# A GRU, attention and expert kernel: the reset gate summed from a kept and a fresh part, with its neighbours reordered

## The chip, the cores and the metric

The kernel runs on one core of one Trainium2 chip. The metric is the device time of one execution in microseconds. The core has a matrix engine (PE), whose weight loads are listed apart (PEld), a vector engine (DVE), a scalar engine (ACT), a general engine (POOL) and a queueing engine (SP). Each works through its own list of instructions in order, and semaphores order them against each other. DMA transfers go out on a queue of SP (q1) and on one of ACT (q10).

## What is computed

The input `x` holds 32 sequences of 32 tokens with 256 numbers each. Cut to what matters, the reference is:

```
def cell(h, x):                       # 32 steps, one behind the other
    i_r, i_z, i_n = split(x @ W_ih + b_ih)
    h_r, h_z, h_n = split(h @ W_hh + b_hh)
    r, z = sigmoid(i_r + h_r), sigmoid(i_z + h_z)
    n = tanh(i_n + r * h_n)
    return (1 - z) * n + z * h
hs  = scan(cell, cond, x)             # (32, 32, 256)
x   = x + attention(hs)               # 32 heads of 64, rotary positions, causal softmax, output weights
y   = conv(x, cond) + b               # causal, depthwise, 32 taps
out = x + top2_of_8_experts(y)        # silu(y w1) * (y w2) w3, weighted by the router
```

## The kernel before

The kernel is written by hand: every engine has one program, its order is the order of the code, and every wait is written out. It has five stages: the loads and a warm-up of PE, the recurrence (32 steps), a hand-ordered start of the attention (groups 0 and 1), a loop over the other groups of heads, and the convolution and the experts.

The recurrence keeps 128 partitions by 64 columns: four blocks of 64 channels stand on the partitions, each with the 32 sequences. One step on PE is `gru_inputs` (biases and the products of the step's input for the gates R and N) and `gru_state` (bias and input of the gate Z, and then the products of the old state for R, N and Z, 16 small products each). ACT takes the tanh of R (L694), of Z (L696) and of the candidate (L698). DVE multiplies and adds: L896 and L899 make the candidate's sum, L902 the kept half of the old state (`kept`, z times h), L907 `fresh` ((1 - z) times n), L910 the new `state`, L913 its transpose `stateT`, from which PE starts the next step. POOL writes the state to `hs_hi` and `hs_lo`.

From step 16 on, PE also works off pieces of the first group's query and key projection (`project_chunk`): every step two parts of four sequence positions each, the last ones behind the recurrence. A part is six products, since a product of two float32 numbers is taken as three products of float16 numbers (L378 to L380). Then PE turns to the value projection (from L378, `ps_o`) and to the scores (L503). `rotate` on DVE (L928, L932) applies the rotary positions and `softmax_front` (L943) masks the scores; `spread_k` (L736), `exponent`, `spread_p` (L760) and `head_o` are ACT's parts.

In the tail PE turns the residual back (`turn_residual`, L590) into two banks, ACT copies each bank out (`take_residual`, L835), PE convolves the two halves of the channels, DVE transposes the result (`turn_y`, L1054), ACT takes its high part (`head_y`, L829) and DVE its low part (`tail_y`, L1062). The first expert waits for three of these four pieces and for the first bank of the residual, the router for all four.

## Time and profile before

| | before |
|---|---|
| median of 3 runs | 404.36 us (404.17 to 404.87) |
| the profiled execution | 405.47 us |
| its span, first to last instruction | 403.7 us |
| PE busy over the span | 385.3 us (95%) |
| recurrence, first to last tanh of R | 9.7 to 90.3 us |
| attention groups in the loop | 131.0 to 316.6 us |
| first expert's first product | 333.67 us |

Times in rows are microseconds from the start of the span. A timeline row gives the start, the duration, the engine, the source line, the operation, what it writes and reads, how many instructions the row holds, and in brackets how long the engine had been idle and what it waited for. A duration of PE is modelled and contains the run through the array; products that follow each other start closer together than that.

### The profile page before, as it was taken

The page shows a single profiled execution, that of the slowest core. Times are in us where ns is not written, and L with a number is a line of the kernel's source. Part 1 is how long each engine was busy: PE and PEld are TensorE (multiplying, and loading weights), DVE is VectorE, ACT ScalarE, POOL GpSimd, SP SyncE. Part 2 cuts the span into 40 slices and gives each one's busy share as a digit, 9 for nine tenths or more (in the row PEclk, how much of TensorE's full clock was granted, in tenths as well). Part 3 has the DMA queues.
Part 4 walks back from the last instruction along what each step waited for, and adds up shares of the span by engine and source line. Part 5 has one row for each costly group of instructions (what it writes and reads, how often), then busy time and mean ns, then how long its engine had stood idle before and what let it go on. Part 6 is the DMA issues. An engine that isn't in the chain of part 4 may idle for free.

```text
span 403.7 us, 16101 instructions
## 1 busy us (share of the span) xinstructions
PE 385.3 (95%) x6714; PEld 276.3 (68%) x6714; DVE 292.8 (73%) x646; ACT 237.4 (59%) x442; POOL 233.1 (58%) x181
## 2 busy tenths in 40 slices
PE   8888899989979999999999999999999989999996
PEld 4666778875636567666666665665667677888884
DVE  1555544446889969869868878688678976987886
ACT  2346656637688487386586586585677553344332
POOL 9435666664866549949759769669999500000000
PEclk9999999999999999999999999999999998999999
DMA  5960000002010100200301201100000000000000
GB/s 203 427 239 0 2 2 0 0 5 106 2 54 2 54 0 0 104 0 0 104 0 43 60 0 52 52 0 26 26 2 4 0 3 2 2 26 15 14 26 26
DMA packets 5993, 16.98 MB, mean 42 GB/s; under 512 B 976, under 2 KB 2512, under 8 KB 5584
## 3 DMA queue, kind: packets, MB, share of 16 engines
q1 hardware_dynamic: 5408, 16.32, 11.3%
q8 instruction: 19, 0.31, 0.3%
q10 hardware_dynamic: 560, 0.30, 0.3%
q14 instruction: 6, 0.05, 0.0%
HBM read 15.57 MB, written 1.05 MB: 41 GB/s over the span
## 4 chain that ended last, share of the span: by engine, by line
PE 75%; DVE 11%; ACT 5%; issue 3%; POOL 3%; DMA 2%; DVEq 0%; ACTq 0%
PE ps_qk L378 10%; PE ps_qk L379 9%; PE ps_qk L380 9%; PE ps_s L503 6%; PE ps_o L519 5%; PE ps_s L389 4%; PE ps_s L396 4%; PE ps_s L378 4%; PE ps_s L379 4%; PE ps_s L380 4%; PE ps_o L380 3%; PE ps_o L379 3%; PE ps_o L378 3%; ACT k_bd L736 2%; PE ps_o L396 2%
## 5 line engine op out<-in xcount | busy, mean ns | idle before, releaser
L1244 POOL TENSOR_TENSOR arena<-arena 128x1024 f32<-128x1024 f32 x32 | 75.5, 2363 | 46.8 <-DVE arena L932 46.8
L736 ACT COPY k_bd<-arena 32x1024 f32<-32x1024 f32 x64 | 66.8, 1044 | 3.9 <-POOL arena L1244 2.9
L928 DVE TENSOR_TENSOR arena<-ps_qk,tab 128x1024 f32<-128x1024 f32 x32 | 38.8, 1214 | 26.8 <-PE ps_qk L380 26.8
L378 PE MATMUL ps_qk<-hs_hi,w_lo 128*128 128x512 f16 (+2 forms) x184 | 53.6, 315 | 1.9 <-DVE arena L932 1.9
L760 ACT COPY p_bd<-turned 32x512 f32<-32x512 f32 x64 | 39.4, 616 | 25.7 <-DVE turned L961 24.8
L379 PE MATMUL ps_qk<-hs_lo,w_hi 128*128 128x512 f16 (+2 forms) x184 | 53.4, 314 | 0.0
L380 PE MATMUL ps_qk<-hs_hi,w_hi 128*128 128x512 f16 (+2 forms) x184 | 53.4, 314 | 0.0
L378 PE MATMUL ps_s<-o_hi,w_lo 128*128 (+1 forms) x128 | 35.7, 279 | 2.2 <-DVE o_lo L1062 2.2
L379 PE MATMUL ps_s<-o_lo,w_hi 128*128 (+1 forms) x128 | 35.7, 279 | 0.0
L380 PE MATMUL ps_s<-o_hi,w_hi 128*128 (+1 forms) x128 | 35.6, 278 | 0.0
L378 PE MATMUL ps_o<-w_hi,hs_lo 128*128 128x256 f16 x128 | 34.9, 273 | 0.2 <-ACT v_s L753 0.2
L379 PE MATMUL ps_o<-w_lo,hs_hi 128*128 128x256 f16 x128 | 34.9, 273 | 0.0
L380 PE MATMUL ps_o<-w_hi,hs_hi 128*128 128x256 f16 x128 | 34.9, 273 | 0.0
L753 ACT COPY v_s<-ps_o 128x512 f32<-128x512 f32 x32 | 18.5, 582 | 26.5 <-PE ps_o L380 26.3
L1220 POOL CAST hs_hi<-stateT 128x64 f32 (+1 forms) x32 | 15.1, 473 | 28.9 <-DVE stateT L913 28.9
L503 PE MATMUL ps_s<-k_bd,arena 128*32 128x128 f32 x1024 | 31.3, 274 | 0.4 <-ACT k_bd L736 0.4
L503 PEld LDWEIGHTS ps_s<-k_bd,arena 128*32 128x32 f32 x1024 | 27.0, 110 | 5.3 <-issue 4.2
L896 DVE SCALAR_TENSOR_TENSOR cand<-reset,ps_o 128x64 f32<-128x64 f32 x32 | 7.1, 222 | 31.7 <-ACT reset L694 31.7
L396 PE MATMUL ps_s<-w_gru,stateT 128*32 128x64 f32 x1024 | 27.8, 221 | 2.0 <-issue 0.5
L519 PE MATMUL ps_o<-p_bd,v_s 128*64 128x128 f32 x480 | 29.5, 276 | 0.1
L378 PEld LDWEIGHTS ps_qk<-hs_hi,w_lo 128*128 128x128 f16 x184 | 17.3, 97 | 18.0 <-DVE arena L932 2.4
L519 PEld LDWEIGHTS ps_o<-p_bd,v_s 128*64 128x64 f32 x480 | 25.9, 137 | 5.0 <-issue 4.0
(150 smaller groups left out, 1009.1 us busy)
## 6 DMA issues: line engine op xcount, KB each, us to landing
raw_qk<-w_qk_dram SPq DMA_DIRECT2D x6, 512.0 KB, 3.3
arena<-w_first_dram SPq DMA_DIRECT2D x1, 2520.0 KB, 11.7
arena<-w_first_dram SPq DMA_DIRECT2D x1, 2100.0 KB, 16.1
raw_v<-w_v_dram SPq DMA_DIRECT2D x7, 256.0 KB, 2.6
raw_o<-w_o_dram SPq DMA_DIRECT2D x7, 256.0 KB, 2.6
w_gru<-w_conv_dram SPq DMA_DIRECT2D x1, 1024.0 KB, 5.4
xT<-x_t_dram SPq DMA_DIRECT2D x1, 896.0 KB, 4.8
w_gru<-w_ih_dram SPq DMA_DIRECT2D x1, 768.0 KB, 4.8
```

The lines of the kernel that those rows point to most:

```text
L378: pe.matmul(ps, a_lo, b_hi, start=first, stop=False)
L379: pe.matmul(ps, a_hi, b_lo, start=False, stop=False)
L380: return pe.matmul(ps, a_hi, b_hi, start=False, stop=last)
L389: mm = pe.matmul(bank[BATCH * c:BATCH * (c + 1), cols], x_now[:, u, k, :], wih[:, k, c, w_cols], start=False, stop=False, skip_group_check ...
L396: mm = pe.matmul(bank[BATCH * c:BATCH * (c + 1), cols], stateT[:, 1 - u, k, :], whh[:, k, c, w_cols], start=False, stop=(k == KC - 1), ski ...
L503: mm = pe.matmul(ps_s[STEPS * b:STEPS * (b + 1), half, tile * P:(tile + 1) * P], q_s[:, part, seq, :], k_bd[:, part, seq, :, :], start=(pa ...
L519: mm = pe.matmul(attended_in(g, half)[HEAD_DIM * e:HEAD_DIM * (e + 1), hp, tile * P:(tile + 1) * P], v_s[:, half * TILES_H + tile, head * ...
L736: last = nc.scalar.copy(k_bd[rows, :, half * BH:(half + 1) * BH, h, :], k_s[rows, :, half * BH:(half + 1) * BH, :])
L753: nc.scalar.copy(v_s[:, 2 * n:2 * n + 2, :], ps_o[:, n % 2, :]).then_inc(v_ready, 1)
L760: last = nc.scalar.copy(p_bd[part, half, :, STEPS * b:STEPS * (b + 1)], turned[part, half, :, :])
L928: nc.vector.tensor_tensor(into[:, 0].rearrange("p a b t -> p (a b) t"), src.rearrange("p a b t -> p (a b) t"), over(cos, 2 * BH), ALU.mult)
L1244: nc.gpsimd.tensor_tensor(into, both[:, 0], both[:, 1], ALU.add).then_inc(qk_rotated, 1)
```

## The change

- The state products of R no longer take `stateT`. Half of W_hh for R (`whh_half`, made once by ACT) is multiplied with the transpose of `kept`, and W_hh with the transpose of `fresh`; both products add up in the same bank. DVE makes two more transposes in each step (`keptT`, `freshT`), and `state` and `stateT` come behind `freshT`. N and Z still take `stateT`.
- Z has two banks in turn, so its bias and input products stand in `gru_inputs` with those of R and N.
- The projection goes in chunks of 8 sequence positions, one part in each of three steps out of four; the fourth part of all positions is left to the end of the recurrence, as six products of 512 columns.
- The recurrence's weights lie gate by gate, and the load of W_hh is split in two. SP issues the rest of x without waiting for W_hh, and the large weights after step 1's Z. On ACT's queue h0 comes last.
- At the attention's start, DVE rotates the second key half ahead of the second softmax, and ACT spreads half of the keys ahead of the exponent, and `head_o(0, 0)` ahead of `spread_p(0, 1)`.
- In the tail the second half of `turn_residual(1)` comes behind the second convolution, `take_residual(1)` behind the first expert's hidden layer, and y is split in five pieces, of which the first expert waits for three.

```diff
+Y_PIECES = ((0, 0, BH), (0, BH, BATCH), (1, 0, QB), (1, QB, BH), (1, BH, BATCH))
+Y_FIRST = 3
...
-CHUNK = STEPS // A_HALF
+CHUNKS = 4
+CHUNK = STEPS // CHUNKS
+CHUNK_STEPS = 4
...
+        gru_room = turned[:, :, :, :].rearrange("p a r t -> p (a r t)")
+        keptT, freshT = (gru_room[:, n * CW:(n + 1) * CW] for n in range(2))
+        whh_half = gru_room[:, 2 * CW:(2 + KC * CB) * CW]
...
+        def bank_z(u):
+            return ps_s[:, 1, :] if u == 0 else ps_qk[:, 3, :]
...
             sp.dma_start(wih, w_ih).then_inc(wih_loaded, 16)
-            sp.dma_start(whh, w_hh).then_inc(whh_loaded, 16)
-            sp.wait_ge(whh_loaded, 16)
+            sp.dma_start(whh[:, R], w_hh[:, R]).then_inc(whh_loaded[0], 16)
+            sp.dma_start(whh[:, N:Z + 1], w_hh[:, N:Z + 1]).then_inc(whh_loaded[1], 16)
             sp.dma_start(xT[:, :, X_FIRST:STEPS, :], x_t[:, :, X_FIRST:STEPS, :]).then_inc(x_loaded, 16)
+            sp.wait_ge(update_gates, 2)
...
             def gru_inputs(t, u):
                 pe.wait_ge(reset_ready, t + 1)
                 pe.matmul(gate_r, ones16[:, :], bias16[:, CW:2 * CW], start=True, stop=False, skip_group_check=True)
+                pe.matmul(bank_z(u)[:, 0:CW], ones16[:, :], bias16[:, 3 * CW:4 * CW], start=True, stop=False, skip_group_check=True)
                 pe.matmul(gate_n(u), ones16[:, :], bias_n, start=True, stop=False, skip_group_check=True)
                 pe.wait_ge(x_ready, t + 1)
-                add_input(ps_s[:, 0, :], slice(0, CW), slice(CW, 2 * CW), u)
-                add_input(ps_o[:, u, :], slice(0, CW), slice(0, CW), u)
+                add_input(ps_s[:, 0, :], slice(0, CW), R, u)
+                add_input(bank_z(u), slice(0, CW), Z, u)
+                add_input(ps_o[:, u, :], slice(0, CW), N, u).then_inc(x_projected, 1)
             def gru_state(t, u):
-                pe.wait_ge(fresh_ready, t + 1)
-                pe.matmul(gate_z, ones16[:, :], bias16[:, 3 * CW:4 * CW], start=True, stop=False, skip_group_check=True)
-                add_input(ps_s[:, 1, :], slice(0, CW), slice(2 * CW, 3 * CW), u).then_inc(x_projected, 1)
-                pe.wait_ge(whh_loaded, 16)
+                half = whh_half.rearrange("p (k c g) -> p k c g", k=KC, c=CB)
+                pe.wait_ge(half_ready, 1)
+                pe.wait_ge(kept_turned, t + 1)
+                add_state(ps_s[:, 0, :], slice(0, CW), by_batch(keptT), half, last=False)
+                pe.wait_ge(fresh_turned, t + 1)
+                add_state(ps_s[:, 0, :], slice(0, CW), by_batch(freshT), whh[:, R]).then_inc(reset_gates, 1)
+                pe.wait_ge(whh_loaded[1], 16)
                 pe.wait_ge(state_ready, t + 1)
-                add_state(ps_s[:, 0, :], slice(0, CW), slice(0, CW), u).then_inc(reset_gates, 1)
-                add_state(ps_o[:, u, :], slice(CW, 2 * CW), slice(CW, 2 * CW), u).then_inc(cand_gates, 1)
-                add_state(ps_s[:, 1, :], slice(0, CW), slice(2 * CW, 3 * CW), u).then_inc(update_gates, 1)
-            def project_chunk(chunk, pair):
-                steps = bass.ds(chunk * CHUNK, CHUNK)
+                add_state(ps_o[:, u, :], slice(CW, 2 * CW), stateT[:, 1 - u], whh[:, N]).then_inc(cand_gates, 1)
+                add_state(bank_z(u), slice(0, CW), stateT[:, 1 - u], whh[:, Z]).then_inc(update_gates, 1)
+            def project_part(pair, part, steps):
+                cols = slice(part * P, part * P + P)
+                for k in range(KC):
+                    mm = three(ps_qk[:, 2 * pair + part, :].rearrange("p (b t) -> p b t", b=BH)[:, :, steps],
+                               qk_w(w_hi, QK_AT, pair, k)[:, cols], qk_w(w_lo, QK_AT, pair, k)[:, cols],
+                               hs_hi[:, k, 0:BH, steps], hs_lo[:, k, 0:BH, steps], k == 0, k == KC - 1)
+                return mm
+            def project_chunk(chunk, n):
                 pe.wait_ge(hs_saved, chunk * CHUNK + (CHUNK + 2))
...
+                return project_part(n // 2, n % 2, bass.ds(chunk * CHUNK, CHUNK))
...
-            with pe.Fori(0, A_HALF - 2) as i:
-                for u in range(2):
-                    gru_inputs(i * 2 + (STEPS // 2 + u), u)
-                    project_chunk(i, u)
-                    gru_state(i * 2 + (STEPS // 2 + u), u)
-            for t in range(STEPS - 4, STEPS):
+            with pe.Fori(0, CHUNKS - 1) as i:
+                for n in range(CHUNK_STEPS):
+                    t = i * CHUNK_STEPS + (STEPS // 2 + n)
+                    gru_inputs(t, n % 2)
+                    if n > 0:
+                        project_chunk(i, n - 1)
+                    gru_state(t, n % 2)
+            for t in range(STEPS - CHUNK_STEPS, STEPS):
                 gru_inputs(t, t % 2)
-                if STEPS - 3 <= t <= STEPS - 2:
-                    project_chunk(A_HALF - 2, t - (STEPS - 3))
                 gru_state(t, t % 2)
             pe.wait_ge(reset_ready, STEPS + 1)
             keep_clock(KEEP, ps_s[:, 0, :])
-            for pair in range(2):
-                project_chunk(A_HALF - 1, pair).then_inc(qk_projected, 1)
+            for n in range(2):
+                mm = project_chunk(CHUNKS - 1, n)
+            mm.then_inc(qk_projected, 1)
+            project_chunk(CHUNKS - 1, 2)
+            pe.wait_ge(fresh_ready, STEPS + 1)
+            project_part(1, 1, slice(0, STEPS)).then_inc(qk_projected, 1)
...
+            turn_residual(0, range(TILES))
             pe.wait_ge(conv_bd_dve, 1)
             pe.wait_ge(conv_bd_pool, CB - 1)
             convolve(0)
             pe.wait_ge(x2_updated, X2_LAST + 4)
-            turn_residual(1).then_inc(residual_turned, 1)
+            turn_residual(1, range(TILES_H)).then_inc(residual_turned, 1)
             convolve(1)
+            turn_residual(1, range(TILES_H, TILES)).then_inc(residual_turned, 1)
             pe.wait_ge(y_turned, 2)
             keep_clock(KEEP_C, ps_qk[:, 1, :])
...
+                pe.wait_ge(y_split, len(Y_PIECES))
...
                     if first and e == 0:
                         pe.wait_ge(residual_ready, 1)
-                        pe.wait_ge(y_split, 2 * KC - 1)
+                        pe.wait_ge(y_split, Y_FIRST)
                     expand(n, e)
                     if first and e == 1:
                         route_tokens()
-                        pe.wait_ge(residual_ready, 2)
                     if not (first and e < 2):
                         pe.wait_ge(hidden_split, n * EXPERTS + (e - 1))
+                        if first and e == 2:
+                            pe.wait_ge(residual_ready, 2)
                         if not (first and e < 6):
                             pe.wait_ge(combined, n * EXPERTS + (e - 5))
                         contract((e - 2) % EXPERTS)
...
             act.dma_start(bias_raw[:, :], gate_bias).then_inc(bias_loaded, 16)
+            act.dma_start(xT[:, :, 0:X_FIRST, :], x_t[:, :, 0:X_FIRST, :]).then_inc(x_first_loaded, 16)
             act.dma_start(state[:, :], h0).then_inc(h0_loaded, 16)
-            act.dma_start(xT[:, :, 0:X_FIRST, :], x_t[:, :, 0:X_FIRST, :]).then_inc(x_first_loaded, 16)
...
+            act.wait_ge(whh_loaded[0], 16)
+            nc.scalar.activation(whh_half, whh[:, R].rearrange("p k c g -> p (k c g)"), ACT.Copy, scale=0.5).then_inc(half_ready, 1)
...
+            spread_k(1, 0, early)
             exponent(0, 1)
-            spread_k(1, 0, range(PER_GROUP))
+            spread_k(1, 0, late)
+            head_o(0, 0)
             spread_p(0, 1, range(TILE_B // 2))
-            head_o(0, 0)
             head_o(0, 1)
...
             take_residual(0)
-            take_residual(1)
-            head_y(0, 0)
-            head_y(0, 1)
-            head_y(1, 0)
-            head_y(1, 1)
+            for n in range(len(Y_PIECES)):
+                head_y(n)
...
+                    if first and e == 0:
+                        take_residual(1)
...
+                    dve.wait_ge(state_new, t + 1)
                     dve.wait_ge(update_ready, t + 1)
-                    nc.vector.scalar_tensor_tensor(ps_o[:, u, 2 * CW:3 * CW], update, 1.0, state[:, :], ALU.add, ALU.mult)\
-                        .then_inc(kept_ready, 1)
-                    dve.wait_ge(hs_saved, t + 1)
+                    nc.vector.scalar_tensor_tensor(kept, update(u), 1.0, state[:, :], ALU.add, ALU.mult).then_inc(kept_ready, 1)
+                    dve.wait_ge(kept_ready, t + 1)
+                    nc.vector.transpose(keptT, kept).then_inc(kept_turned, 1)
                     dve.wait_ge(cand_ready, t + 1)
-                    nc.vector.scalar_tensor_tensor(fresh[:, :], update, 1.0, cand[:, 1, :], ALU.subtract, ALU.mult)\
+                    nc.vector.scalar_tensor_tensor(fresh[:, :], update(u), 1.0, cand[:, 1, :], ALU.subtract, ALU.mult)\
                         .then_inc(fresh_ready, 1)
                     dve.wait_ge(fresh_ready, t + 2)
-                    nc.vector.scalar_tensor_tensor(state[:, :], ps_o[:, u, 2 * CW:3 * CW], 0.5, fresh[:, :], ALU.mult, ALU.add)\
-                        .then_inc(state_new, 1)
+                    nc.vector.transpose(freshT, fresh[:, :]).then_inc(fresh_turned, 1)
+                    nc.vector.scalar_tensor_tensor(state[:, :], kept, 0.5, fresh[:, :], ALU.mult, ALU.add).then_inc(state_new, 1)
+                    dve.wait_ge(hs_saved, t + 1)
                     dve.wait_ge(state_new, t + 2)
                     nc.vector.transpose(stateT[:, u, :, :].rearrange("p e b -> p (e b)"), state[:, :]).then_inc(state_ready, 1)
...
             rotate(1, 0, 0)
+            rotate(1, 0, 1)
             softmax_front(0, 1)
-            rotate(1, 0, 1)
             softmax_back(0, 1)
             rotate(1, 1, 0)
```

On DVE one step of the recurrence reads as follows before the change (`ps_o` of L902 is the kept half):

```order
L896 SCALAR_TENSOR_TENSOR cand<-reset,ps_o 128x64
L899 SCALAR_TENSOR_TENSOR cand<-cand,ps_o 128x64
L902 SCALAR_TENSOR_TENSOR ps_o<-ps_s,state 128x64
L907 SCALAR_TENSOR_TENSOR fresh<-ps_s,cand 128x64
L910 SCALAR_TENSOR_TENSOR state<-ps_o,fresh 128x64
L913 STREAM_TRANSPOSE stateT<-state 128x64
```

After the change the same step reads (`turned` holds `keptT` and `freshT`):

```order
L943 SCALAR_TENSOR_TENSOR cand<-reset,ps_o 128x64
L946 SCALAR_TENSOR_TENSOR cand<-cand,ps_o 128x64
L950 SCALAR_TENSOR_TENSOR ps_o<-ps_s,state 128x64
L952 STREAM_TRANSPOSE turned<-ps_o 128x64
L954 SCALAR_TENSOR_TENSOR fresh<-ps_s,cand 128x64
L957 STREAM_TRANSPOSE turned<-fresh 128x64
L958 SCALAR_TENSOR_TENSOR state<-ps_o,fresh 128x64
L962 STREAM_TRANSPOSE stateT<-state 128x64
```

A transpose has come in on either side of `fresh`, and `stateT` is the eighth instruction of the step where it was the sixth.

On PE the second step of a pair in the first half of the recurrence, before:

```order
L402 MATMUL ps_s<-bias,ones 128x64
L403 MATMUL ps_o<-bias,ones 128x128
L389 MATMUL ps_s<-w_gru,x_now 32x64 x8
L389 MATMUL ps_o<-w_gru,x_now 32x64 x8
L410 MATMUL ps_s<-bias,ones 128x64
L389 MATMUL ps_s<-w_gru,x_now 32x64 x8
L396 MATMUL ps_s<-w_gru,stateT 32x64 x8
L396 MATMUL ps_o<-w_gru,stateT 32x64 x8
L396 MATMUL ps_s<-w_gru,stateT 32x64 x8
```

The same step after the change (`ps_qk` is the second bank of Z):

```order
L429 MATMUL ps_s<-bias,ones 128x64
L430 MATMUL ps_qk<-bias,ones 128x64
L431 MATMUL ps_o<-bias,ones 128x128
L416 MATMUL ps_s<-w_gru,x_now 32x64 x8
L416 MATMUL ps_qk<-w_gru,x_now 32x64 x8
L416 MATMUL ps_o<-w_gru,x_now 32x64 x8
L423 MATMUL ps_s<-turned 32x64 x8
L423 MATMUL ps_s<-w_gru,turned 32x64 x8
L423 MATMUL ps_o<-w_gru,stateT 32x64 x8
L423 MATMUL ps_qk<-w_gru,stateT 32x64 x8
```

The bias and input products of Z stand with the others now, and there is one group of state products more, for R from `keptT` and from `freshT`. (Each of these products counts twice in the trace, where one group is x16.)

In the tail DVE had the pieces of y in this order:

```order
L1054 STREAM_TRANSPOSE arena<-ps_qk 128x512 x2
L1062 SCALAR_TENSOR_TENSOR o_lo<-arena,conv_bs,o_hi 128x512
L1054 STREAM_TRANSPOSE arena<-ps_qk 128x512
L1062 SCALAR_TENSOR_TENSOR o_lo<-arena,conv_bs,o_hi 128x512 x2
L1054 STREAM_TRANSPOSE arena<-ps_qk 128x512
L1062 SCALAR_TENSOR_TENSOR o_lo<-arena,conv_bs,o_hi 128x512
```

After the change:

```order
L1103 STREAM_TRANSPOSE arena<-ps_qk 128x512 x2
L1111 SCALAR_TENSOR_TENSOR o_lo<-arena,conv_bs,o_hi 128x512
L1103 STREAM_TRANSPOSE arena<-ps_qk 128x256
L1111 SCALAR_TENSOR_TENSOR o_lo<-arena,conv_bs,o_hi 128x512
L1111 SCALAR_TENSOR_TENSOR o_lo<-arena,conv_bs,o_hi 128x256
L1103 STREAM_TRANSPOSE arena<-ps_qk 128x256
L1103 STREAM_TRANSPOSE arena<-ps_qk 128x512
L1111 SCALAR_TENSOR_TENSOR o_lo<-arena,conv_bs,o_hi 128x256
L1111 SCALAR_TENSOR_TENSOR o_lo<-arena,conv_bs,o_hi 128x512
```

The third piece, the last that the first expert waits for, is half as wide, and the two others of the second half of the channels come after it.

## Rows read from the trace of the kernel before

**Rows 1.** Windows, recurrence and attention groups: us, busy by engine (count), PEclk, DMA share, GB/s.

```profile
9.70:90.30 80.60, 73.70 (x3254) 58.83 (x3246) 39.69 (x186) 44.26 (x146) 48.36 (x73) 1.00 0.21 86
...
131.00:316.60 185.60, 185.16 (x2061) 121.27 (x2062) 149.57 (x219) 125.27 (x175) 146.43 (x86) 1.00 0.09 29
```

**Rows 2.** Source line L694, the reset gate's tanh: ns min/median/max, first and last start.

```profile
L694 ACT ACTIVATE reset<-ps_s x32: 223/223/224, 9.7 to 90.3; 128x64 f32<-128x64 f32 x32
```

**Rows 3.** Timeline of one step: start us, us, engine line op out<-in xcount [idle before].

```profile
14.04 0.24 DVE L913 STREAM_TRANSPOSE stateT<-state 128x64 f32<-128x64 f32 x1
14.43 0.43 PE L396 MATMUL ps_s<-w_gru,stateT 128*32 128x64 f32 x16
...
14.92 0.22 ACT L694 ACTIVATE reset<-ps_s 128x64 f32<-128x64 f32 x1 [1.35 <-PE ps_s L396]
...
15.23 0.22 DVE L896 SCALAR_TENSOR_TENSOR cand<-reset,ps_o 128x64 f32<-128x64 f32 x1 [0.95 <-ACT reset L694]
...
15.37 0.21 ACT L696 ACTIVATE ps_s<-ps_s 128x64 f32<-128x64 f32 x1 [0.22 <-PE ps_s L396]
...
15.49 0.22 DVE L899 SCALAR_TENSOR_TENSOR cand<-cand,ps_o 128x64 f32<-128x64 f32 x1
15.63 0.23 DVE L902 SCALAR_TENSOR_TENSOR ps_o<-ps_s,state 128x64 f32<-128x64 f32 x1
...
15.74 0.26 ACT L698 ACTIVATE cand<-cand 128x64 f32<-128x64 f32 x1 [0.17 <-DVE cand L899]
...
16.10 0.23 DVE L907 SCALAR_TENSOR_TENSOR fresh<-ps_s,cand 128x64 f32<-128x64 f32 x1 [0.25 <-ACT cand L698]
16.36 0.22 DVE L910 SCALAR_TENSOR_TENSOR state<-ps_o,fresh 128x64 f32<-128x64 f32 x1
```

**Rows 4.** Timeline of ACT in the prologue.

```profile
7.82 0.26 ACT L686 ACTIVATE state<-state 128x64 f32<-128x64 f32 x1 [1.12 <-DMA state<-h_dram]
```

**Rows 5.** DMA queues from 5.0 to 6.5 us: packets, MB, share of 16 engines.

```profile
q1 hardware_dynamic: 99, 0.60, 95.8%
q10 hardware_dynamic: 92, 0.02, 7.1%
```

**Rows 6.** DMA issues, page: KB each, median us from issue to landing.

```profile
arena<-w_first_dram SPq DMA_DIRECT2D x1, 2520.0 KB, 11.7
```

**Rows 7.** Windows behind the recurrence, columns as in rows 1.

```profile
93.89:94.58 0.69, 0.69 (x25) 0.69 (x24) 0.03 (x1) 0.69 (x2) 0.00 (x0) 1.00 0.98 416
94.60:103.80 9.20, 9.20 (x66) 5.79 (x62) 8.31 (x11) 6.75 (x7) 5.97 (x3) 1.00 0.10 43
```

**Rows 8.** Timeline, attention start: the first and the last of 12 products, two waits.

```profile
114.69 0.39 PE L378 MATMUL ps_qk<-hs_hi,w_lo 128*128 128x512 f16 x1
114.82 0.70 DVE L943 TENSOR_TENSOR ps_s<-ps_s,tab 128x512 f32<-128x512 f32 x1 [1.42 <-PE ps_s L503]
...
117.07 0.38 PE L380 MATMUL ps_qk<-hs_hi,w_hi 128*128 128x512 f16 x1
...
119.36 0.39 PE L378 MATMUL ps_qk<-hs_hi,w_lo 128*128 128x512 f16 x1 [1.91 <-DVE arena L932]
```

**Rows 9.** Timeline, tail between the convolutions and the experts.

```profile
326.49 0.69 DVE L1046 TENSOR_TENSOR hs_lo<-arena,hs_hi 128x512 f16<-128x512 f32 x1 [0.16 <-ACT hs_hi L823]
326.93 1.06 PE L590 MATMUL ps_o<-tab,x 128*128 128x128 f32 x8
...
328.93 1.02 ACT L835 COPY arena<-ps_o 128x1024 f32<-128x1024 f32 x1
...
330.60 0.75 DVE L1062 SCALAR_TENSOR_TENSOR o_lo<-arena,conv_bs,o_hi 128x512 f16<-128x512 f32 x1 [2.20 <-ACT o_hi L829]
331.27 0.71 DVE L1054 STREAM_TRANSPOSE arena<-ps_qk 128x512 f32<-128x512 f32 x1
...
333.67 0.27 PE L378 MATMUL ps_s<-o_hi,w_lo 128*128 128x256 f16 x1 [2.20 <-DVE o_lo L1062]
```

**Rows 10.** Window of the first experts, columns as in rows 1.

```profile
334.10:337.50 3.40, 3.40 (x18) 2.35 (x16) 1.33 (x4) 1.51 (x3) 0.00 (x0) 0.50 0.00 0
```

98 lines of the change are left out of this document (50 added, 48 removed).

## The prediction

> **What bounds the kernel now.** I read the windows first: where PE is busy all the time, only less work for PE helps; where it waits, a chain of several engines sets the pace. The attention loop is of the first kind, 185.16 of 185.60 us [rows 1], and the change doesn't touch it. The recurrence looks like it with 73.70 of 80.60 us, but PE's durations there contain the run through the array, and the timeline tells the truth: each step is a chain. The transpose `stateT` starts at 14.04, PE's products for R 0.39 later, the tanh of R 0.49 after that, L896 0.31, L899 0.26, the candidate's tanh 0.25, `fresh` 0.36, `state` 0.26 [rows 3], and the next `stateT` another 0.26: 2.58 us. The 32 tanhs run from 9.7 to 90.3 [rows 2], so 31 such steps take 80.0 and some slower ones at the loops' seams 0.6. Before and behind it stand the prologue and a tail in which PE waits, 2.20 us ahead of the first expert [rows 9].
>
> The sum below is made against the profiled execution, 405.47 us; the median of the runs shown is 1.11 lower, and the sum is carried over to it.
>
> **Prologue, +1.3.** h0 is now the third transfer on ACT's queue, behind the 128 KB of the first x. Its landing starts the chain: ACT scales it at 7.82, having waited 1.12 for it [rows 4]. From 5.0 to 6.5 us the DMA engines served both queues piece for piece, 99 pieces from SP and 92 from ACT, though SP's hold 0.60 MB and ACT's 0.02 [rows 5]; that is 0.40 MB/us. So ACT's 512th piece has to be paired with SP's 512th. Until now h0's last piece was ACT's 256th and stood against W_ih and W_hh; the 256 pieces that come ahead of it now stand against the rest of x, which SP now issues without a wait, about 448 KB more. 0.448/0.40 = 1.1 us: h0 lands near 8.9 instead of 7.8. Then ACT makes `whh_half` from 512 columns ahead of the first step: between a tanh of 64 columns, 0.26 [rows 3], and a copy of 1024, 1.02 [rows 9], I estimate 0.6, of which most lies beside PE's first products; 0.2 are left. Bounds 0 (h0 not late) and 1.6.
>
> *The rule beside it.* The Trainium skill ("DMA: Bandwidth & Descriptors", Queues, rings and completion order) has a DMA engine take a whole packet, typically some 9 to 17 descriptors, from one ring before it turns to the next. By that rule h0 would come soon after the first x. The 99 against 92 pieces fit a turn of one piece as well as equal packets, so the trace doesn't exclude it; it is rival C.
>
> **Recurrence, -4.0.** Let T be the start of the new transpose `freshT`, 0.26 behind `fresh`. PE's products on it start at T+0.39, the tanh of R at T+0.88 and L896 could start at T+1.19, all by the intervals above. R alone thus saves `state`'s 0.26, and the step would be 2.32. But L896 also needs N, and N takes `stateT`. `state` no longer depends on the instruction ahead of it, and two such DVE instructions started 0.14 apart (L899 at 15.49, L902 at 15.63) [rows 3]; so `state` T+0.14, `stateT` T+0.40, N's products T+0.79. They take the 0.43 of a row, and with 0.06 to 0.13 for the signal L896 starts at T+1.28 to 1.35. Its chain is as before (0.26, 0.25, 0.36, 0.26): next T after 2.41 to 2.48. The update comes third: Z's products start 0.22 behind N's (the tanhs of R and Z are 0.45 apart with two groups between them [rows 3]), its tanh at T+1.50, `kept` at T+1.76 to 1.80, `keptT` 0.26 on, so that DVE is free for `fresh` at T+2.16 to 2.22, just when the candidate is there. I take 2.45: 0.13 less in 31 steps is 4.0. Bounds 2.2 (2.51, `keptT` in the way) and 5.3 (2.41).
>
> What is hidden: the 48 bias and input products lie under the candidate's chain, and a third input group of 0.2 there moves ahead of `keptT`'s products at T+2.43 and is out of the way of `freshT`'s at T+2.84. The projection part, 6 products, fits in the same gap (six products of 128 columns are some 0.3 us). POOL was busy 48.36 of 80.60 [rows 1], 1.56 for each of 31 steps, and can follow a step of 2.45. If the room on PE is gone, a part's 0.3 stands ahead of `freshT`'s products in 12 steps, 3.6 in all.
>
> Small ones: the last step's `stateT`, which releases the last piece, is 0.14 behind where `state` alone put it, +0.15. The loop over four steps is a longer body, and I put +0.2 (0 to 0.9) on its first pass, since the 0.6 of slower steps lie at such seams.
>
> **Large loads later, 0.** SP issues them at about 14 us, behind step 1's Z, 2.520 MB first. That transfer took 11.7 us from issue to landing when it shared the queue with the rest of x [rows 6], so it lands by 25.7 at the latest. ACT first wants it in step 6, at about 25. The cover is thin: if it is gone, ACT stands still until the load is there, under 1 us once.
>
> **Behind the recurrence, +1.57.** PE had 24 products of 64 columns left, 0.69 us [rows 7], and then worked 9.20 of 9.20 us up to 103.80 without a gap, with the first group's start waiting for it. Now there are 18 of 128 columns and 6 of 512. Twelve products of 512 columns, 114.69 to 117.07 for 11 intervals, are 0.216 each [rows 8]; by columns 18 x 0.054 + 6 x 0.216 = 2.27, 1.57 more. As PE is the bound there, this goes through whole. Bounds 1.2 (something ends late in any case) and 1.7.
>
> **Reordered start, -0.7.** DVE sat idle 1.42 before L943, waiting for scores, and PE later 1.91 for DVE's L932 [rows 8]. With the second rotation moved ahead into DVE's gap, that product wait goes, and what follows the group comes earlier by less than half of it, because ACT's and POOL's parts are next in line. Bounds 0.3 and 0.9.
>
> **Tail, -2.9.** Of the second `turn_residual`, the second bank's 8 products (326.93 to 327.80) go behind the convolution, which then starts when its operand is ready, 326.49 + 0.69 = 327.2 [rows 9], and ends 0.5 earlier. ACT's second copy of a bank, 1.02, no longer stands ahead of y: DVE's 2.20 of idle time before L1062 ended with ACT's `o_hi` [rows 9]. And the last piece that the first expert needs is half as wide. The transpose of that piece starts at about 329.9 instead of 331.27, its high and low part take about 0.45 each more, and PE starts near 331.5 instead of 333.67, 2.1 us earlier. The wait of PE goes with it. Behind it the granted clock was 0.50 for 3.40 us with PE busy throughout [rows 10], 1.2 GHz, half of which, 1.7, comes back if the clock stays at 2.4. Against that the router still needs all five pieces and ACT makes its copy of 1.02 between the first hidden layers: 0.8 to 1.3 of new waiting. Bounds 1.2 and 3.8; I take 2.9, nearer the higher end, since the clock fell right behind a wait that mostly goes.
>
> **Sum.** 1.3 - 4.0 + 0.15 + 0.2 + 1.57 - 0.7 - 2.9 = -4.4: the median becomes 400.0.
>
> **Rivals.** What can be told from no change here is about 0.2%, 403.55 to 405.17.
> - *B: only `fresh` counts.* N's products come in time and the step is 2.32: -8.1 instead of -4.0, 395.9. For it: 0.09 to 0.16 us is all that N lacks. Against: that lag repeats in every row of the step. 0.08.
> - *C: the prologue is not late*, the packets' rule: 1.3 less, 398.7. Against: 99 to 92. 0.13.
> - *D: slower; the update path decides.* Z is third in line on PE, then its tanh, `kept` and `keptT` stand on DVE ahead of `fresh`. If `fresh` can't start before T+2.39, the step is 2.65, a loss of 2.2 instead of a gain of 4.0: +1.8 instead of -4.4, 406.2. It decides from a step of 2.59 on, where the recurrence no longer pays for the rest (the other terms add up to -0.4). For it: DVE has two more instructions in each step; against: 0.17 would have to come on top. 0.07.
> - *E: the tail gives 1.2 only*, as the router waits and the clock falls anyway: 401.7. 0.12.
> - *F: DVE's instructions do not overlap.* Then `state` starts 0.22 behind `freshT` instead of 0.14, and `keptT` delays `fresh` likewise: a step of 2.55, -0.9 instead of -4.0, 403.1. Against it: the 0.14 of rows 3. [...] 0.05.
> - *A, the forecast*, 400.0: 0.55.
>
> **How the numbers follow.** A's own range, from the bounds of its terms taken partly together, is 398 to 402.6. With C, E and F inside, 397.5 to 403.2 leaves out B, D and the ends of A, together 0.20. Slower: D but for its lower end, and a hundredth of A's, 0.06. Same: the rest of D, an end of A and of F, 0.06. Faster 0.88.
>
> **What would show it.** The period of R's tanh: 2.45 (B 2.32, F 2.55, D over 2.59). The start of ACT's scaling of h0 at 8.9 and of the first tanh at 11.0. L896 waiting for PE's N instead of for ACT. Products of 512 columns behind the recurrence, 2.3 us of them. No wait of PE for L932's successor. The first expert near 331.5 less what came before it, and a full clock in its first microseconds. I am wrong if a step is outside 2.41 to 2.51, if h0 lands before 8, or if the tail returns less than 1.2.

## The result: slower, 409.13 us against 404.62

The changed kernel took 409.13 us (median of 4 runs, 408.74 to 410.10), the kernel before in the same series 404.62: a ratio of 1.0098 on record (not quite the quotient of the two medians, 1.011) with a 95% interval from 1.0063 to 1.0133. The forecast was 400.0 with a range from 397.5 to 403.2. The profiled execution has a span of 407.6 us, 3.9 more than before.

These rows show where the time went. They give the first and the last start of two lines of ACT, the tanh of R (to be read beside [rows 2]) and the attention's exponent, after the change; the exponent before ran from 108.0 to 308.5.

```profile
L737 ACT ACTIVATE reset<-ps_s x32: 223/223/226, 13.2 to 97.1; 128x64 f32<-128x64 f32 x32
...
L786 ACT ACTIVATE ps_s<-soft x16: 601/602/603, 116.1 to 315.8; 128x512 f32<-128x512 f32 x16
```

With the start of the tanhs taken to two digits from the timelines (9.73 and 90.31 before, 13.24 and 97.08 after) the span splits like this:

| term | forecast | measured |
|---|---|---|
| up to the first tanh of R | +1.3 | +3.5 (13.24 - 9.73) |
| 31 steps at their usual pace | -4.0 | -1.4 (2.535 instead of 2.58) |
| slower steps within the recurrence | +0.2 | +4.7 (83.84 - 80.58 + 1.4) |
| last state to the projection | +0.15 | -0.3 |
| projection behind the recurrence | +1.57 | +1.6 (2.31 - 0.69) |
| reordered start of the attention | -0.7 | -0.8 (the exponents' shift: 8.1 first, 7.3 last) |
| tail | -2.9 | -3.4 (407.6 - 315.8 against 403.7 - 308.5) |
| sum | -4.4 | +3.9 |

A usual step is one at the pace that most steps keep; what other steps took beyond it is in the row below. The sum missed by 8.3 us: 4.5 in the slower steps, 2.6 in the pace and 2.2 in the prologue, against 1.0 the other way in the rest.

The lower part of the table went as forecast. The windows (us, busy by engine and count, PEclk, DMA share, GB/s) answer to [rows 7] and [rows 10]: the projection is 2.31 us of PE without a gap, and at the first expert the granted clock is 1.00 now, where it was 0.50.

```profile
100.37:102.68 2.31, 2.31 (x24) 1.60 (x25) 1.33 (x2) 2.00 (x2) 0.00 (x0) 1.00 0.57 234
337.43:341.43 4.00, 4.00 (x35) 3.18 (x34) 3.67 (x8) 2.06 (x4) 0.00 (x0) 1.00 0.02 4
```

The upper three terms are the miss. **The usual step**, to be read beside [rows 3]:

```profile
17.60 0.24 DVE L957 STREAM_TRANSPOSE turned<-fresh 128x64 f32<-128x64 f32 x1
...
17.77 0.18 DVE L958 SCALAR_TENSOR_TENSOR state<-ps_o,fresh 128x64 f32<-128x64 f32 x1
...
18.06 0.24 DVE L962 STREAM_TRANSPOSE stateT<-state 128x64 f32<-128x64 f32 x1
18.40 0.22 ACT L737 ACTIVATE reset<-ps_s 128x64 f32<-128x64 f32 x1 [0.99 <-PE ps_s L423]
18.45 0.43 PE L423 MATMUL ps_o<-w_gru,stateT 128*32 128x64 f32 x16
...
19.03 0.22 DVE L943 SCALAR_TENSOR_TENSOR cand<-reset,ps_o 128x64 f32<-128x64 f32 x1 [0.72 <-PE ps_o L423]
...
19.48 0.23 DVE L950 SCALAR_TENSOR_TENSOR ps_o<-ps_s,state 128x64 f32<-128x64 f32 x1
...
19.74 0.25 DVE L952 STREAM_TRANSPOSE turned<-ps_o 128x64 f32<-128x64 f32 x1
...
19.92 0.18 DVE L954 SCALAR_TENSOR_TENSOR fresh<-ps_s,cand 128x64 f32<-128x64 f32 x1
20.14 0.24 DVE L957 STREAM_TRANSPOSE turned<-fresh 128x64 f32<-128x64 f32 x1
```

As the forecast had it, R's tanh is early (18.40), and L943 waits for PE's N (`ps_o`) instead of for ACT; so it is in 22 of the 32 steps, and in the other ten the profile names ACT. `kept` (L950) and `keptT` (L952) come just ahead of `fresh`, 0.89 behind L943, where 0.87 were taken. But the round from `freshT` to `freshT` is 2.54, because three links are a few hundredths longer than I took them: `state` 0.17 behind `freshT` (0.14), `stateT` 0.29 behind that (0.26), L943 0.58 behind N's start (0.49 to 0.56). The way from L943 to the next `freshT` is not longer, 1.11 against 1.13.

**The slower steps.** Steps 17 to 21 took 2.83, 3.59, 3.71, 3.28 and 2.83 us, steps 30 and 31 3.12 and 3.85. In the timeline of PE the engine waits there for nothing that the profile shows:

```profile
57.75 0.43 PE L423 MATMUL ps_qk<-w_gru,stateT 128*32 128x64 f32 x16 [0.85 <-issue]
61.47 0.41 PE L423 MATMUL ps_s<-w_gru,stateT 128*32 128x64 f32 x11 [0.88 <-issue]
65.16 0.31 PE L423 MATMUL ps_qk<-w_gru,stateT 128*32 128x64 f32 x6 [0.79 <-issue]
```

At such times packets come on a queue, q8, that is neither SP's nor ACT's. This is its line in the page's list of queues after the change (before: 19 packets, 0.31 MB):

```profile
q8 instruction: 21, 0.34, 0.4%
```

They are 16 KB each. The trace has them in this stretch from 55.21 to 56.36, 58.97 to 60.19 and 62.67 to 63.79, 3.7 us apart, and each of PE's waits ends 1.3 to 1.4 us after one has landed. From this comes the theory for the experiments: PE's program comes in blocks, and where its instructions run for the first time and in a row, it is used up faster than it comes.

**The prologue.** ACT's row in the timeline answers to [rows 4]:

```profile
10.75 0.26 ACT L727 ACTIVATE state<-state 128x64 f32<-128x64 f32 x1 [4.01 <-DMA state<-h_dram]
```

The DMA queues from 9.0 to 10.6 us, with the columns of [rows 5]; 21 packets of ACT's queue, h0's last ones with their signals, are still under way there.

```profile
q1 hardware_dynamic: 82, 0.24, 37.4%
q10 hardware_dynamic: 21, 0.00, 1.3%
```

h0 came 2.93 later than before, not 1.1. PE idled from 7.9 to 11.2, and its first step then ran at a mean granted clock of 0.62, falling from the upper to the lower level on the way (columns as in [rows 1]):

```profile
11.20:13.20 2.00, 2.00 (x92) 2.00 (x96) 0.21 (x2) 0.62 (x2) 0.13 (x1) 0.62 0.03 8
```

This makes up the rest of the 3.5. A run below with the same prologue, the one with a short second loop, bears it out: there the clock stayed at 1.00, and the first tanh came 1.84 behind the scaling of h0 instead of 2.49. So 0.6 of the 3.5 belongs to the execution and not to the change.

```profile
10.69 0.26 ACT L730 ACTIVATE state<-state 128x64 f32<-128x64 f32 x1 [3.81 <-DMA state<-h_dram]
...
12.53 0.22 ACT L740 ACTIVATE reset<-ps_s 128x64 f32<-128x64 f32 x1 [0.77 <-PE ps_s L423]
```

### The profile page after: what moved, and what is told of

Its sections match the earlier page's. It is cut to its first block, busy times and chain, and to the rows that moved or that the text cites. A ratio compares the mean times of both kernels' runs of the same rounds, so it can differ in the third digit from the quotient of the medians.

```text
span 407.6 us, 16997 instructions
## 1 busy us (share of the span) xinstructions
PE 387.8 (95%) x7111; PEld 281.2 (69%) x7111; DVE 303.3 (74%) x714; ACT 237.7 (58%) x444; POOL 233.2 (57%) x181
## 4 chain that ended last, share of the span: by engine, by line
PE 72%; DVE 12%; POOL 6%; issue 4%; ACT 4%; DMA 2%; DVEq 0%; ACTq 0%; POOLq 0%
PE ps_qk L405 9%; PE ps_qk L407 8%; PE ps_qk L406 8%; PE ps_s L423 6%; PE ps_s L542 5%; PE ps_o L558 5%; PE ps_s L416 4%; PE ps_o L407 3%; PE ps_o L406 3%; PE ps_o L405 3%; POOL arena L1295 3%; PE ps_o L423 3%; PE ps_s L405 3%; PE ps_s L406 3%; PE ps_s L407 3%
## 5 line engine op out<-in xcount | busy, mean ns | idle before, releaser
L405 PE MATMUL ps_qk<-hs_hi,w_lo 128*128 128x512 f16 (+2 forms) x146 | 50.9, 354 | 0.4 <-POOL hs_lo L1273 0.4
L406 PE MATMUL ps_qk<-hs_lo,w_hi 128*128 128x512 f16 (+2 forms) x146 | 50.8, 353 | 0.0
L407 PE MATMUL ps_qk<-hs_hi,w_hi 128*128 128x512 f16 (+2 forms) x146 | 50.8, 353 | 0.0
L943 DVE SCALAR_TENSOR_TENSOR cand<-reset,ps_o 128x64 f32<-128x64 f32 x32 | 7.1, 221 | 26.4 <-PE ps_o L423 17.6
L405 PE MATMUL ps_qk<-o_hi,w_lo 128*128 128x512 f16 x64 | 24.3, 380 | 0.8 <-DVE o_lo L1020 0.7
L405 PEld LDWEIGHTS ps_qk<-hs_hi,w_lo 128*128 128x128 f16 x146 | 14.2, 98 | 15.7 <-issue 1.4
```

The costliest lines, as they stand in the source:

```text
L405: pe.matmul(ps, a_lo, b_hi, start=first, stop=False)
L406: pe.matmul(ps, a_hi, b_lo, start=False, stop=False)
L407: return pe.matmul(ps, a_hi, b_hi, start=False, stop=last)
```

## Experiments

Ratios are to the kernel before on the same chip, whose medians in the four series were 404.6 to 405.4; in brackets stand the ratio and its 95% interval. How much less than the changed kernel a run took is the difference of two medians of different series; by the ratios it comes out up to 0.7 us smaller.

### The loads: x behind W_hh, h0 second, x behind the first step

```diff
+            sp.wait_ge(whh_loaded[0], 16)
+            sp.wait_ge(whh_loaded[1], 16)
             sp.dma_start(xT[:, :, X_FIRST:STEPS, :], x_t[:, :, X_FIRST:STEPS, :]).then_inc(x_loaded, 16)
```

> The changed kernel with one edit: SP waits for W_hh again before it issues the rest of x; h0 stays last on ACT's queue. Theory 1 (the engines serve both queues piece for piece, so h0's pieces stand against whatever SP has queued): with nothing of SP left behind W_hh, h0 is there at about 7.8 us instead of 10.75, the first tanh of R at 10.0 to 10.3 instead of 13.24, and the whole is 3 us shorter, near 406. Theory 2 (h0 is late because it is the third transfer of its queue): ACT's scaling of h0 stays near 10.7 and the time near 409.

ACT scaled h0 at 8.32 and the first tanh came at 10.17, as theory 1 has it but for half a microsecond of h0. Yet the time was 409.06 (1.0110, 1.0058 to 1.0162) instead of 406: step 2 took 5.24 us, 2.7 too many. PE's timeline shows most of it:

```profile
14.53 0.36 PE L425 MATMUL ps_o<-w_gru,stateT 128*32 128x64 f32 x11 [1.82 <-issue]
```

And its DMA queues, first from 9 to 12 and then from 12 to 14 us:

```profile
q1 hardware_dynamic: 219, 0.78, 85.3%
...
q1 hardware_dynamic: 53, 0.13, 16.6%
q8 instruction: 1, 0.02, 2.9%
```

The program's block comes at 12.12, when the rest of x is nearly through. N's products stand in two parts, from 12.44 on, and those of Z follow at 14.74, 2.1 us later than usual. The other 0.6 came behind that, where the granted clock was at its lower level:

```profile
15.60:19.00 3.40, 3.40 (x127) 3.08 (x119) 1.78 (x9) 1.15 (x6) 0.95 (x2) 0.50 0.88 285
```

The second edit puts h0 ahead of the first x again:

```diff
             act.dma_start(bias_raw[:, :], gate_bias).then_inc(bias_loaded, 16)
+            act.dma_start(state[:, :], h0).then_inc(h0_loaded, 16)
             act.dma_start(xT[:, :, 0:X_FIRST, :], x_t[:, :, 0:X_FIRST, :]).then_inc(x_first_loaded, 16)
-            act.dma_start(state[:, :], h0).then_inc(h0_loaded, 16)
```

> The changed kernel with one edit: h0 is the second transfer on ACT's queue again, the first x the third; SP still issues the rest of x without a wait. Theory 1: h0 lands by 7, but the first x takes its place as the late one, near 10; the first tanh of R stays within 0.5 us of 13.24 and the time within 0.5 of 409. Theory 2: the time falls by about 3, to 406.

h0 was scaled at 6.86 and the first x took its place as the late one, 9.75. The first tanh came at 11.70, a gain of 1.5 us where theory 1 had at most 0.5 and theory 2 about 3; the time was 408.07 (1.0070, 1.0037 to 1.0102). What stands third on ACT's queue beside SP's large pieces is late, whatever it is; but h0 is later in that place (10.75) than the first x (9.75).

The third edit lets the rest of x wait for the first step:

```diff
+            sp.wait_ge(update_gates, 1)
             sp.dma_start(xT[:, :, X_FIRST:STEPS, :], x_t[:, :, X_FIRST:STEPS, :]).then_inc(x_loaded, 16)
```

> The changed kernel with one edit: SP issues the rest of x behind the first step's Z instead of at once. h0 then has no rest of x beside it, as in the run in which x waited for W_hh, and the first tanh comes at 10.2. In that run step 2 took 5.24 us, while PE waited 1.82 us for nothing that the profile shows, and a program block that had been due since about 9.7 came at 12.1, when the load of x was nearly through. Theory 1 (the block stands behind the load of x): with x later the block comes near 10, no step of the first three takes over 2.7, and the time falls by about 3, to 406. Rival (the block comes when it comes, or step 2 waits for x itself): step 2 stays near 5, the time near 409.

406.82 (1.0041, 1.0017 to 1.0066), 2.3 less than the changed kernel, where 3 were expected. The first tanh came at 10.09 and the block at 10.37, so the block is not late without the load beside it. Step 2 still took 3.26, 0.7 too many, for two causes:

```profile
12.36 0.27 PE L424 MATMUL ps_o<-w_gru,stateT 128*32 128x64 f32 x3
12.85 0.36 PE L424 MATMUL ps_o<-w_gru,stateT 128*32 128x64 f32 x11 [0.22 <-issue]
...
13.06 0.43 PE L424 MATMUL ps_qk<-w_gru,stateT 128*32 128x64 f32 x14
...
15.57 0.22 ACT L738 ACTIVATE reset<-ps_s 128x64 f32<-128x64 f32 x1 [1.25 <-DMA xT<-x_t_dram]
...
17.84 0.23 ACT L738 ACTIVATE reset<-ps_s 128x64 f32<-128x64 f32 x1 [0.96 <-PE ps_s L424]
```

PE still waited for its program: Z's products start 0.70 behind N's, which is 0.22 in a usual step. And ACT waited for x itself, but not for 1.25: it idles 0.96 ahead of this tanh in the next step too, so x cost about 0.3. The rest of the missing gain lies elsewhere: in this execution the steps 29 to 31 lost 2.9 us to the usual pace, 1.0 more than in the changed kernel, though nothing was edited there.

### The length of PE's loops

The first run is the kernel before with its second loop written over four steps, the same instructions in the same order:

```diff
-            with pe.Fori(0, A_HALF - 2) as i:
-                for u in range(2):
-                    gru_inputs(i * 2 + (STEPS // 2 + u), u)
-                    project_chunk(i, u)
-                    gru_state(i * 2 + (STEPS // 2 + u), u)
+            with pe.Fori(0, (A_HALF - 2) // 2) as i:
+                for n in range(4):
+                    gru_inputs(i * 4 + (STEPS // 2 + n), n % 2)
+                    project_chunk(i * 2 + n // 2, n % 2)
+                    gru_state(i * 4 + (STEPS // 2 + n), n % 2)
```

> The kernel before with one edit: PE's second loop runs over four steps in a pass instead of two, three passes instead of six, with the same instructions in the same order. Theory 1 (PE's program arrives in blocks of 16 KB about 3.7 us apart, and the first pass through a long body waits for them): the steps 17 to 20 lose 1 to 2 us together, the time is 405.5 to 406.5. Rival (the stalls of the changed kernel come from its own waits or banks): no step loses more than the 0.44 that is lost already, 404.5.

407.31 (1.0056, 1.0026 to 1.0087), about 2 us slower by the loop's length alone. Its waits are like those of the changed kernel, in a kernel without split gate, second bank or new transposes:

```profile
55.85 0.31 PE L389 MATMUL ps_o<-w_gru,x_now 128*32 128x64 f32 x4 [0.87 <-issue]
59.93 0.19 PE L380 MATMUL ps_qk<-hs_hi,w_hi 128*128 x1 [0.83 <-issue]
```

Steps 18 and 19 took 3.76 and 3.29, steps 30 and 31 3.04 and 2.97 (2.65 and 2.57 before). The last four steps, which the edit leaves alone, wait too; but this much they also do without it, in another execution of the same program (the run with the tail alone, below).

Three runs shorten PE's program in the changed kernel: a short second loop, the last four steps as a loop, and everything in one loop. First the short second loop (cut):

```diff
-            with pe.Fori(0, CHUNKS - 1) as i:
-                for n in range(CHUNK_STEPS):
...
+            with pe.Fori(0, A_HALF - 2) as i:
+                for u in range(2):
+                    gru_inputs(i * 2 + (STEPS // 2 + u), u)
+                    project_short(i, ((0,), (1, 2))[u])
+                    gru_state(i * 2 + (STEPS // 2 + u), u)
```

> The changed kernel with one edit: PE's second loop has two steps in a pass and six passes, with the three parts of a chunk of 4 sequence positions spread over the two steps; the same columns are projected, the last four steps and what follows are as in the changed kernel. Theory 1 (the first pass of a loop waits for program blocks, one in about 3.7 us): the steps 17 to 21 lose 1 to 1.5 us instead of 3.5 and the time falls by 2 to 2.5, to 407. Rival (the second bank of Z or the extra transposes stall these steps): no change, 409.

406.49 (1.0040, 1.0018 to 1.0061), 2.6 less. From step 15 to step 21 it lost 1.4 us to the usual pace, the changed kernel 3.6. In the profiled executions another 0.7 of the gain lies ahead of the first tanh, by the clock, and has nothing to do with the loop.

Then the last four steps:

```diff
-            for t in range(STEPS - CHUNK_STEPS, STEPS):
-                gru_inputs(t, t % 2)
-                gru_state(t, t % 2)
+            with pe.Fori(0, 2) as i:
+                for u in range(2):
+                    gru_inputs(i * 2 + (STEPS - 4 + u), u)
+                    gru_state(i * 2 + (STEPS - 4 + u), u)
```

> The changed kernel with one edit: the last four steps stand as a loop of two passes of two steps, where they were four steps in a row; the instructions are the same. Theory 1: the steps 30 and 31 lose 0.3 to 0.8 instead of 1.9, the time falls by 1 to 1.5, to 408. Rival: no change, 409.

406.95 (1.0061, 1.0042 to 1.0080), 2.2 less by the medians and 1.5 by the ratios, where 1 to 1.5 were expected. Steps 30 and 31 took 2.53 and 2.54; nothing was lost there.

Then all steps in one loop (cut):

```diff
-            with pe.Fori(0, A_HALF) as i:
+            with pe.Fori(0, A_LOOPS) as i:
...
+            pe.wait_ge(hs_saved, STEPS + 2)
+            for pair in range(2):
+                for part in range(2):
+                    mm = project_part(pair, part, slice(0, STEPS))
+                mm.then_inc(qk_projected, 1)
```

> The changed kernel with all 32 steps in one loop of two steps, and the whole projection behind the recurrence, 24 products of 512 columns. Theory 1: all steps behind the first pass take 2.53, so that the recurrence loses 4.9 us of its 83.8; the projection takes 5.2 instead of 2.3; together 2 us less, 407. Rival (the step is longer whenever PE also projects): the steps fall below 2.50, as PE has nothing else to do.

407.53 (1.0064, 1.0040 to 1.0089). From the first to the last tanh it took 78.8 us, 31 steps of 2.54 on average, and PE's timeline has no wait on "issue" in between:

```profile
L725 ACT ACTIVATE reset<-ps_s x32: 203/223/225, 13.2 to 92.0; 128x64 f32<-128x64 f32 x32
```

So 5.0 of the recurrence's 83.8 us go when all steps run the same short code, and the usual step is 2.53 whether or not PE also projects: it is the chain. In the time only 1.6 us of it are seen, since the projection now takes 5.2 us instead of 2.3.

### The tail and the attention's start alone

The kernel before with the attention's start and the tail of the diff, and nothing else of it; these are some of its lines.

```diff
+            rotate(1, 0, 1)
             softmax_front(0, 1)
-            rotate(1, 0, 1)
...
+            turn_residual(1, range(TILES_H)).then_inc(residual_turned, 1)
             convolve(1)
+            turn_residual(1, range(TILES_H, TILES)).then_inc(residual_turned, 1)
```

> The kernel before with only the reordered start of the attention and the new tail; the loads, the recurrence and the projection units are those of before. If these two parts are worth in the kernel before what they are worth in the changed one (0.8 and 3.4 us by the two traces), the time is 400.2 to 400.6. Rival (the tail gains because something else moved ahead of it, as the convolution's weights or the router's): 402 or more.

402.02 (0.9926, 0.9901 to 0.9951), 3.4 less than the kernel before in the same series, where 4.2 were expected. The time meets the rival's mark, 402 or more, but its mechanism doesn't show: in the profile the exponents' shift fell by 0.8 from the first to the last, as in the changed kernel, and PE's last product came 69.87 us behind the first transpose of y instead of 73.13, 3.3 us less. So both parts are worth what they were worth there. What is missing can lie in the recurrence: steps 17 and 30 took 3.29 and 3.55 in this execution, 3.02 and 2.65 in the one of before, with the same program for the recurrence. These waits differ from one execution to the next.

### The three repairs together

The edits of the runs with x behind the first step, with the short second loop and with the last steps as a loop, in one kernel.

> The changed kernel with three edits that ran alone before: the rest of x behind the first step's Z (3.0 us by that run), two steps in a pass of PE's second loop (2.6), the last four steps as a loop (2.2). If the three losses are separate places of the program, they add up: the first tanh at 10.1, the recurrence 79.5 to 80.5 us long, the time 401 to 402.5. Rival (a block that comes in time at one place is late at the next): 404 or more.

404.44 (0.9987, 0.9963 to 1.0012): better by 4.7 than the changed kernel, but the rival was right that the gains don't add up. (The 3.0 of the expectation was the gain at the first tanh; the time had gained 2.3.) The first tanh came at 10.18; the recurrence took 81.1 instead of the 79.5 to 80.5, since each of the two new loops lost about 1 us in its first pass (steps 18 and 30: 3.60 and 3.61). The loop over the last steps had lost nothing in the run of its own, so a wait that is gone in one place can come back in another. Beside the kernel with the tail alone, 402.02, the recurrence of the change costs 2.4 even so. Against the profile of the kernel before these are 0.45 to the first tanh, 0.5 over the recurrence and 1.6 in the projection; the split is rough, as the recurrence in the profile of the tail alone took 1.1 more than in the kernel before.

### N split like R

The kernel of the run before with N's state products split as well; DVE makes the second half-sized weight (cut):

```diff
-                add_state(ps_s[:, 0, :], slice(0, CW), by_batch(keptT), half, last=False)
+                add_state(ps_s[:, 0, :], slice(0, CW), by_batch(keptT), half[:, 0], last=False)
+                add_state(ps_o[:, u, :], slice(CW, 2 * CW), by_batch(keptT), half[:, 1], last=False)
...
+                add_state(ps_o[:, u, :], slice(CW, 2 * CW), by_batch(freshT), whh[:, N]).then_inc(cand_gates, 1)
-                add_state(ps_o[:, u, :], slice(CW, 2 * CW), stateT[:, 1 - u], whh[:, N]).then_inc(cand_gates, 1)
```

> The kernel of the run before (x later, short loops), with the candidate's gate N split as R is: its state products take keptT and freshT too, with a second half-sized weight that DVE makes in the prologue; only Z still takes stateT. Theory (the step is 2.53 and not 2.32 because L943 waits for N, which waits for stateT): N then starts 0.22 behind R's products and the step falls to 2.28 to 2.35, the recurrence by 5 to 7 us against the kernel with x later and short loops. PE has 16 more products of 64 columns in each step, so a longer program: 1 to 2 us may go in first passes. Time 395 to 398. Rival (the update path Z, kept, keptT or PE's own work sets the step as soon as N doesn't): 2.45 or more, 400 or more.

406.68 (1.0038, 1.0015 to 1.0061), not the 395 to 398 of the theory. In the steps theory and rival each got a half. Where PE doesn't project, the step fell to 2.355, and L950 (the former L943) waits for ACT's tanh of R again:

```profile
40.65 0.22 DVE L950 SCALAR_TENSOR_TENSOR cand<-reset,ps_o 128x64 f32<-128x64 f32 x1 [0.55 <-ACT reset L742]
```

That N hung on `stateT` was what kept the step from the 2.32 of rival B. Where PE projects, the step is 2.79. In the window from 60 to 82 us PE is busy 21.64 of 22.00, but that share proves nothing, as it is no lower in the next run, with a step of 2.35 (the rows of both runs); the next run decides.

```profile
60.00:82.00 22.00, 21.64 (x1114) 18.90 (x1103) 12.52 (x63) 13.38 (x40) 13.97 (x21) 1.00 0.00 0
...
60.00:82.00 22.00, 21.77 (x1237) 19.24 (x1236) 15.02 (x76) 13.89 (x44) 16.38 (x23) 1.00 0.00 0
```

The first tanh came at 13.23, since DVE's copy of N's half took 2.69 us, where ACT's of R's half took 0.61, and since the granted clock was at 0.50 behind it. POOL cleared a buffer up to 11.33, and DVE's copy ended at 11.60:

```profile
4.37 6.96 POOL L1271 MEMSET k_bd<- 128x4096 f32 x2
...
8.91 2.69 DVE L943 TENSOR_SCALAR soft<-w_gru 128x512 f32<-128x512 f32 x1
```

Then the same with both halves made by ACT, all steps in one loop, and the projection behind it, as in the run with one loop (cut; the lines against the run before, whose DVE copy is gone):

```diff
-            nc.scalar.activation(whh_half[:, 0:KC * CB * CW], whh[:, R].rearrange("p k c g -> p (k c g)"), ACT.Copy, scale=0.5).then_inc(half_ready, 1)
+            act.wait_ge(whh_loaded[1], 16)
+            nc.scalar.activation(whh_half, whh[:, R:N + 1].rearrange("p n k c g -> p (n k c g)"), ACT.Copy, scale=0.5).then_inc(half_ready, 1)
```

> Two runs put together: R and N both from keptT and freshT, with ACT making both half-sized weights in one copy (DVE's took 2.69 us in the run before), and all 32 steps in one loop of two steps with the whole projection behind it; the rest of x behind the first step's Z. In the run before, the steps without projection parts took 2.355, those with parts 2.79. Theory (there PE's own products set the step, and the parts are the difference): all steps take 2.35 to 2.36, the first tanh comes at 10.5, the last near 85, the projection takes 5.2; time 398.5 to 400.5. Rival (the half of the recurrence behind step 16 is slower for another reason, as POOL or ACT with the weights' halves): steps of 2.6 or more remain, time over 402.

400.00 (0.9878, 0.9852 to 0.9905), the fastest kernel of the study; the one with the tail alone comes next. Every step from the fourth on takes 2.35 or 2.36, although ACT and POOL still make the weights' halves behind step 16, so the rival is out, which leaves PE's own products for the 2.79. That the time is the forecast's 400.0 is chance, since its step is 2.35 instead of 2.45 and its projection 5.2 instead of 2.3. The last tanh starts at 84.5, against 90.3 before and 97.1 after the change:

```profile
L732 ACT ACTIVATE reset<-ps_s x32: 223/223/225, 10.8 to 84.5; 128x64 f32<-128x64 f32 x32
```

## Why the prediction was wrong

**The step that failed** is the small term "I put +0.2 (0 to 0.9) on its first pass". The slower steps measured +4.7 in its place, which alone takes the forecast's -4.4 to +0.1. Against the usual pace the steps 17 to 21, in the loop's first pass, lost 3.6 us (0.5 before), and the steps 30 and 31, in the last four steps in a row, lost 1.9 (0.1 before); for these the sum had no term at all. I had read the 0.6 us of slower steps at the loops' seams of the kernel before, but as a constant, not as the first sign of a limit.

One step of PE has 115 products and as many weight loads after the change (3 biases and 7 groups of 16), 99 before. Four steps in a row are then 920 instructions and, with the loop's 18 products, 956; the two steps of the loop before were 444. Counting them would have shown that the first pass doubles. The Trainium skill ("Advanced Engine Details and Errata", ISA Cache) says that an engine's program is held in lines of 16 KB, 256 instructions; the 16 KB packets of q8 agree. By that count the loop before needs 1.7 lines in its first pass and the loop after 3.7, an estimate from that page. In the trace about 3.7 us pass from one packet to the next while PE waits for them, against a step of 2.53. The long loop in the kernel before, the short loop and the rolled last steps in the changed one, and the single loop show that it is the length of the new code that counts; that q8's packets are PE's is inferred from the times alone.

**Recurrence, -4.0.** The mechanism was right in every part (N is what L943 waits for, the update comes just in time), and only the size was off: -1.4, outside my bounds of 2.2 to 5.3, with a step of 2.535 where I had called myself wrong beyond 2.51. I took the intervals at their shortest. A gain of 0.13 that is the difference of six intervals doesn't bear errors of 0.02 to 0.09 in several of them. That PE's end reaches DVE later (0.58) than ACT (0.49) had no row of its own in the trace before, and I bounded it too narrowly, by 0.06 to 0.13 on the duration; it was 0.15. The parts of the projection stand in nine steps, not in twelve, but they cost nothing where I had put nothing: the steps 22 to 28 are no longer than the others.

**Prologue, +1.3.** It measured +3.5, outside my bounds of 0 to 1.6. The pairing of pieces was right: from 6.5 to 8.5 us both queues started as many.

```profile
q1 hardware_dynamic: 207, 0.71, 89.5%
q10 hardware_dynamic: 207, 0.07, 14.8%
```

That the rest of x delays h0 is shown by the run with x behind W_hh (h0 at 8.32). Rival C was not what happened, as h0 was late; whether the engines turn after one piece or after equal packets the counts don't tell. But I took the mean of the engines. h0 is there when its last packet is, and 21 of the queue's packets were still to come at 9.0 us, where the mean had ended. The lower clock in the first step came on top, 0.6; the sum had no term for it.

**Projection, attention's start, tail.** +1.57, -0.7 and -2.9 against +1.6, -0.8 and -3.4. The first expert started at 338.83, 4.40 behind the first transpose of y, where it was 6.57 before: the 2.1 of the forecast. The clock stayed at its upper level (1.00), so the 1.7 came back; that leaves about 0.4 for the router's new wait, less than the 0.8 to 1.3 that I had put. Rival E is out, and the run with the tail alone gave the same 3.3 in the kernel before.

**Rivals.** D forecast a slower kernel, by the update path. The kernel is slower, but not by that: the usual step is shorter than before, and L943 waits for N, not `fresh` for `keptT`. B's 2.32 was met, nearly, only with N split as well. F's 2.55 is the nearest to the measured 2.535, and yet its mechanism is not what happened: `state` starts 0.17 behind `freshT`, which lasts 0.24, so the instructions do overlap. The number came close because other links were longer.

**What stays open.** Which DMA engine is behind with h0's last pieces, and why, isn't told by the records. Nor was it tried why the same program's waits differ between executions; that the kernel before ranged over 4.1 us within the runs of one series (403.28 to 407.39), and the last kernel over 0.6, fits such waits but is only argued. DVE's copy took four times as long as ACT's and ended 0.27 after POOL's clearing of a buffer; whether it waited for POOL was not tried.

## What to carry to other kernels

Where a chain is shortened by rearranging PE's work, count the instructions of each pass of a loop and of code in a row, and look for waits on "issue" beside packets of kind "instruction": a longer body can cost more in its first pass than it saves in all passes. Where several gates hang on a late operand, splitting one of them off moves the wait to the next: with R alone the step went from 2.58 to 2.53, with R and N to 2.35, and Z could stay. And a transfer is there when its last packet is; what is put last on a queue beside a large load can be later than the mean rate says.

## What the hardware showed unexpectedly

- Where PE ran new code in a row, packets of 16 KB came about 3.7 us apart, and PE could go on 1.3 to 1.5 us after one had landed; a loop that had run once went on without them. That the packets are PE's program is inferred from these times.
- Such a packet came late beside a bulk load: at 12.1 us with 0.78 MB of x under way from 9 to 12, at 10.4 without it.
- In the recurrence a DVE instruction started 0.14 to 0.19 behind the one ahead of it if it didn't need its result, while that one is listed with 0.18 to 0.25; it started 0.22 to 0.29 behind if it did.
- A copy of 128x512 took ACT 0.61 and DVE 2.69 us in the prologue, while POOL cleared a buffer.
- After much the same idle time of PE in the prologue, 3.27 and 3.07 us, the granted clock fell to 0.50 within the first step in one execution and stayed at 1.00 in another; this was worth 0.65 us up to the first tanh.
